# Expert stage of a decoder kernel: rows gathered through an inverted table instead of scattered, router moved into the cross-attention

### What is the reference?

```python
x = _layernorm(x + _L0_xattn_ref(x, ctx_1024, Wq, Wk, Wv, Wo))
probs = softmax(x @ router_w.T)
token_probs, probs_idx = top_k(probs, 2)
gates = sum(token_probs[..., None] * one_hot(probs_idx, 8), axis=-2)
for e in range(8):
    y = gelu(x @ wg_w[e].T + wg_b[e], approximate=False)
    h = y * (x @ w1_w[e].T + w1_b[e])
    acc += (h @ w2_w[e].T + w2_b[e]) * gates[:, e, None]
x = _layernorm(x + acc)
```

### Which lines change?

The router's products move into slots of the cross-attention, batch by batch, and their sums are kept in an SBUF tile `m_lg`; its weights are loaded ahead. There each normed batch is also stored to a DRAM tensor `xd`, in its own order. The scatters, `xs` and the zero fill of `xs` go. In the expert stage VectorE splits each position into block and row (a shift by 7), builds one-hot tables of both in bf16 in four rounds, and TensorE multiplies them in 32 products: the result holds, for each row of each of the 39 blocks, the tile and the row in it where that row of `x` lies. From this GpSimd gathers each block straight from `xd` into its buffer, one indirect transfer for a block. The gates are transposed in four banks, and the bias rounds have banks of their own: three rounds of products run ahead of the table's, the fourth behind them, and two of the four additions come ahead of the first block's transposition. SyncE's weight loads no longer follow the scatter.

```diff
-        xs = nc.dram_tensor("xs", (NBLK * BLK, D), F32, kind="Internal").ap()
+        xd = nc.dram_tensor("xd", (NT * P, D), F32, kind="Internal").ap()
...
-                sp.wait_ge(s["zt"], 1)
-                xsz = xs.rearrange("(p r) d -> p (r d)", p=P)
-                zn = zt.shape[1]
-                for q in range(16):
-                    sp.e.dma_start(xsz[:, q * zn:(q + 1) * zn], zt[:]).then_inc(g["xz"], 16)
...
+                    ("wo", -2, 1), ("res", -2, 1), ("rt", -3, 0)],
...
+                        elif name == "rt":
+                            bank = take(pe, "rt", v, j)
+                            pe.wait_ge(ln["xt"], 4 * (9 + b))
+                            pe.wait_ge(xw["rw"], 16)
+                            for t_ in range(4):
+                                for kk in range(2):
+                                    m_ = pe.e.matmul(bank[:, t_ * 8:t_ * 8 + 8], xT[:, kk, b * S + t_ * P:b * S + t_ * P + P], rt["rw"][:, kk, :],
+                                                     start=kk == 0, stop=kk == 1)
+                            m_.then_inc(s["rt"], 1)
...
+                act.e.dma_start(rt["rw"][:], a["m_rw"]).then_inc(xw["rw"], 16)
...
+                        elif name == "rt":
+                            act.wait_ge(s["rt"], v // 8 + 1)
+                            act.e.activation(rt["lg"][:, v // 8 * 4:v // 8 * 4 + 4, :], ring.bank("rt", v, j)[:, 0:32].rearrange("p (t e) -> p t e", e=8),
+                                             ACT.Copy).then_inc(mx["lg"], 1)
...
+                        elif name == "tp" and j == 1:
+                            b = v // 8
+                            sp.wait_ge(ln["nrm"], 4 * (9 + b))
+                            sp.e.dma_start(xd.rearrange("(t p) d -> p t d", p=P)[:, 4 * b:4 * b + 4, :], x[:, 4 * b:4 * b + 4, :]).then_inc(mx["sc"], 16)
...
+            def half(w, q, n):
+                return w[:].bitcast(BF16)[:, q % 2 * 1024:q % 2 * 1024 + 8 * n]
+            rowb = [half((GB, G)[q // 2], q, P).rearrange("p (i n) -> p i n", i=8) for q in range(4)]
+            blkb = [half((U, H[0])[q // 2], q, 2 * NBLK).rearrange("p (i c n) -> p i c n", i=8, c=2) for q in range(4)]
+            iota = cst[:, 80 + NBLK:80 + NBLK + P]
...
+            bias_banks = ((2, 6), (0, 2), (1, 4), (3, 0))
...
+                if j == 0:
+                    pe.wait_ge(m["b2x"], 2)
                 pe.wait_ge(m["xt"], j)
-                pe.wait_ge(m[f"xb{j % 3}"], 16 * (j // 3 + 1))
+                pe.wait_ge(mx[f"xb{j % 3}"], 16 * (j // 3 + 1))
...
+            def pe_bias(pe, i):
+                q, first = bias_banks[i]
+                for h in range(2):
+                    for t in range(2):
+                        r = pe.e.matmul(one_bank[first + h][:, t * D:(t + 1) * D], gT[:, 4 * q + 2 * h + t, :], b2[:], start=True, stop=True)
+                    r.then_inc(m["b2m"], 1)
...
             def pe_prog(pe):
                 enter(pe, 2)
-                pe.wait_ge(ln["xt"], 4 * 12)
-                pe.wait_ge(m["rw"], 16)
-                pe_router(pe, A[0], rw, 8, m["rt"])
...
                 for q in range(4):
-                    pe_take(pe, a_bias(q, 0))
                     for t in range(4):
-                        r = pe.e.transpose(A[a_bias(q, 0) % 2][0:8, t * P:(t + 1) * P], gates[:, 4 * q + t, :], ident[:])
+                        r = pe.e.transpose(one_bank[2 + q][0:8, t * P:(t + 1) * P], gates[:, 4 * q + t, :], ident[:])
                     r.then_inc(m["gtp"], 1)
-                    pe.wait_ge(m["gT"], q + 1)
-                    for h in range(2):
-                        pe_take(pe, a_bias(q, 1 + h))
-                        bank = A[a_bias(q, 1 + h) % 2]
-                        for t in range(2):
-                            r = pe.e.matmul(bank[:, t * D:(t + 1) * D], gT[:, 4 * q + 2 * h + t, :], b2[:], start=True, stop=True)
-                        r.then_inc(m["b2m"], 1)
+                pe.wait_ge(m["gT"], 4)
+                for i in range(3):
+                    pe_bias(pe, i)
+                for i in range(2 * NT):
+                    pe.wait_ge(m["inv"], i // 8 + 1)
+                    r = pe.e.matmul(A[0][:, 0:2 * NBLK], rowb[i // 8][:, i % 8, :], blkb[i // 8][:, i % 8].rearrange("p c j -> p (c j)"), start=i == 0, stop=i == 2 * NT - 1)
+                r.then_inc(m["im"], 1)
+                pe.wait_ge(m["idx"], 1)
+                pe_bias(pe, 3)
                 pe_turned(pe, 0)
...
-                dve.wait_ge(ln["xt"], 4 * 12)
                 v, nr = dve.e, [0]
 
                 def then(r):
@@ -1500,10 +1520,10 @@
                     r.then_inc(m["chain"], 1)
                     nr[0] += 1
                     dve.wait_ge(m["chain"], nr[0])
-                lg = A[0][:, 0:NT * 8].rearrange("p (t e) -> p t e", e=8)
-                dve.wait_ge(m["rt"], 1)
-                then(v.tensor_reduce(red[:, 0, :], lg, AX.X, ALU.max))
-                v.tensor_tensor(p8, lg, wide(red[:, 0, :], 8), ALU.subtract).then_inc(m["lg"], 1)
+                lg = rt["lg"]
+                dve.wait_ge(mx["lg"], 4)
+                then(v.tensor_reduce(red[:, 0, :], lg[:], AX.X, ALU.max))
+                v.tensor_tensor(p8, lg[:], wide(red[:, 0, :], 8), ALU.subtract).then_inc(m["lg"], 1)
...
+                dve.wait_ge(m["posi"], 1)
+                then(v.tensor_scalar(hii[:], posi[:], 7, None, ALU.logical_shift_right))
+                then(v.tensor_copy(hi2[:], hii[:]))
+                then(v.scalar_tensor_tensor(lo2[:], hi2[:], -float(P), two[:], ALU.mult, ALU.add))
+                for q in range(4):
+                    r = slice(8 * q, 8 * q + 8)
+                    lo8, hi8 = (w[:, 4 * q:4 * q + 4, :].rearrange("p t i -> p (t i)") for w in (lo2, hi2))
+                    v.tensor_tensor(rowb[q], wide(lo8, P), iota.unsqueeze(1).broadcast_to([P, 8, P]), ALU.is_equal)
+                    then(v.tensor_tensor(eqb[q % 2][:], wide(hi8, NBLK), turn.unsqueeze(1).broadcast_to([P, 8, NBLK]), ALU.is_equal))
+                    v.tensor_tensor(blkb[q], eqb[q % 2][:].unsqueeze(2).broadcast_to([P, 8, 2, NBLK]),
+                                    ptc[:, r, :].unsqueeze(3).broadcast_to([P, 8, 2, NBLK]), ALU.mult).then_inc(m["inv"], 1)
+                dve.wait_ge(m["im"], 1)
+                then(v.tensor_copy(idxf[:], A[0][:, NBLK:2 * NBLK]))
+                then(v.scalar_tensor_tensor(idxf[:], A[0][:, 0:NBLK], float(P), idxf[:], ALU.mult, ALU.add))
+                v.tensor_copy(idxi[:], idxf[:]).then_inc(m["idx"], 1)
+                dve.wait_ge(mx["sc"], 16 * NB)
+
+                def bias(i):
+                    q, first = bias_banks[i]
+                    for h in range(2):
+                        xv = x[:, 4 * q + 2 * h:4 * q + 2 * h + 2, :]
+                        dve.wait_ge(m["b2m"], 2 * i + h + 1)
+                        v.tensor_tensor(xv, one_bank[first + h].rearrange("p (t d) -> p t d", t=2), xv, ALU.add).then_inc(m["b2x"], 1)
+
+                def turned(j):
+                    dve.wait_ge(m["xtp"], j + 1)
+                    dve.wait_ge(m["up"], 2 * (j - 1))
+                    v.tensor_copy(XBT[j % 2][:], Xb[:, 0:D].rearrange("p (k n) -> p k n", k=2)).then_inc(m["xt"], 1)
+                for i in range(2):
+                    bias(i)
+                turned(0)
+                for i in range(2, 4):
+                    bias(i)
                 dve.wait_ge(m["gate"], 1)
                 for i in range(2):
                     then(v.tensor_tensor(low[:], pos[:], wide(two[:, :, i], 8), ALU.is_equal))
                     then(v.tensor_tensor(low[:], low[:], gates[:], ALU.mult))
                     then(v.tensor_reduce(gab[:, i, :], low[:], AX.X, ALU.add))
-                dve.wait_ge(mx["sc"], 16 * 32)
-                for q in range(4):
-                    for h in range(2):
-                        xv = x[:, 4 * q + 2 * h:4 * q + 2 * h + 2, :]
-                        dve.wait_ge(m["b2m"], 2 * q + h + 1)
-                        v.tensor_tensor(xv, A[a_bias(q, 1 + h) % 2].rearrange("p (t d) -> p t d", t=2), xv,
-                                        ALU.add).then_inc(m["b2x"], 1)
-
-                def turned(j):
-                    dve.wait_ge(m["xtp"], j + 1)
-                    dve.wait_ge(m["up"], 2 * (j - 1))
-                    v.tensor_copy(XBT[j % 2][:], Xb[:, 0:D].rearrange("p (k n) -> p k n", k=2)).then_inc(m["xt"], 1)
-                turned(0)
...
 
             def pool_prog(pool):
                 enter(pool, 2)
-                pool.wait_ge(ln["xt"], 4 * 12)
                 pool.e.dma_start(wl["qkw"][:], a["l_qkw"].partition_broadcast(P)).then_inc(lw["b"], 16)
                 pool.e.dma_start(wl["bo"][:], a["l_bo"].partition_broadcast(P)).then_inc(lw["b"], 16)
                 pool.e.dma_start(wy["bo"][:], a["y_bo"].partition_broadcast(P)).then_inc(yw["bo"], 16)
-                pool.wait_ge(g["xz"], 16 * 16)
-                pool.wait_ge(m["posi"], 1)
```

(93 more changed lines are left out.)

### Where does the old version spend its time?

One profiled execution on the slowest core, in us unless ns is written; L12 is line 12 of the kernel. 1 busy time (PEld: TensorE's weight loads), 2 busy tenths in 40 slices (PEclk: granted clock), 3 DMA queues, 4 the chain that ended last, 5 costly groups with the idle time before them and its releaser, 6 DMA issues.

```text
span 2922.6 us, 37134 instructions
## 1 busy us (share of the span) xinstructions
PE 2626.0 (90%) x14078; PEld 1525.1 (52%) x14078; DVE 1452.7 (50%) x3178; ACT 1096.0 (37%) x1534; POOL 968.9 (33%) x628
## 2 busy tenths in 40 slices
PE   6787999999999999983799999567999999889997
PEld 3343455555555555543466666345434344458886
DVE  3443555555555555542233333246677766545455
ACT  3543344444444444440112212123476766641111
POOL 4665455555555555573100000231212211110001
PEclk8897999999999999995799999879799999879999
DMA  4001000000000000002899999400000000000000
GB/s 170 9 9 55 13 17 26 12 17 12 26 12 17 12 12 17 6 1 91 316 387 394 391 385 393 163 29 1 25 27 17 17 20 9 13 8 28 22 22 31
DMA packets 65521, 236.08 MB, mean 81 GB/s; under 512 B 17224, under 2 KB 34016, under 8 KB 49472
## 3 DMA queue, kind: packets, MB, share of 16 engines
q1 hardware_dynamic: 59936, 217.05, 19.9%
q0 software_dynamic: 3248, 8.92, 1.0%
q10 hardware_dynamic: 2160, 7.74, 0.7%
HBM read 216.63 MB, written 16.91 MB: 80 GB/s over the span
## 4 chain that ended last, share of the span: by engine, by line
PE 79%; ACT 7%; DVE 6%; issue 5%; POOL 3%; DMA 0%; POOLq 0%; ACTq 0%; DVEq 0%; SPq 0%
PE PS L1395 9%; PE PS L670 8%; PE PS L653 6%; PE PS L700 6%; PE PS L1966 6%; PE PS L1413 5%; PE PS L707 4%; PE PS L1954 4%; ACT y_P L1116 3%; PE PS L1044 3%; PE PS L685 3%; PE PS L1061 2%; PE PS L1027 2%; PE PS L723 2%; PE PS L657 2%
## 5 line engine op out<-in xcount | busy, mean ns | idle before, releaser
L874 POOL TENSOR_TENSOR x_A<-x_A,x_P 128x1024 f32<-128x1024 f32 x192 | 453.7, 2363 | 219.3 <-ACT x_P L760 204.6
L809 DVE CUSTOM_DVE_ANT_0 x_junk<-PS,x_mb 128x512 bf16<-128x512 f32 x512 | 331.0, 685 | 340.9 <-PE PS L685 340.5
L1167 DVE TENSOR_REDUCE y_Mx<-PS 128x1 f32<-128x512 f32 x512 | 326.0, 684 | 125.0 <-PE PS L1061 123.3
L760 ACT ACTIVATE x_P<-PS,x_kb 128x1024 f32<-128x1024 f32 x256 | 271.7, 1112 | 221.7 <-PE PS L657 219.6
L1116 ACT ACTIVATE y_P<-PS 128x1024 f32<-128x1024 f32 x256 | 248.5, 1024 | 129.0 <-PE PS L1044 127.3
L1395 PE MATMUL PS<-m_w,m_xt 128*128 128x512 f32 x624 | 282.5, 596 | 0.6 <-DVE m_xt L1567 0.6
L670 PE MATMUL PS<-x_P,x_V 128*64 128x512 f32 x1024 | 246.1, 602 | 0.0
L653 PE MATMUL PS<-x_Q,x_K 64*128 64x512 f32 x1536 | 227.6, 400 | 0.0
L1966 PE MATMUL PS<-n_xp,n_wp 128*128 128x512 f32 x816 | 211.0, 408 | 4.3 <-POOL n_wp L2082 4.3
L1395 PEld LDWEIGHTS PS<-m_w,m_xt 128*128 128x128 f32 x624 | 116.2, 191 | 116.5 <-issue 114.6
L1966 PEld LDWEIGHTS PS<-n_xp,n_wp 128*128 128x128 f32 x816 | 154.5, 190 | 37.4 <-POOL n_wp L2082 6.0
(11 more groups left out here) (295 smaller groups left out, 4118.1 us busy)
## 6 DMA issues: line engine op xcount, KB each, us to landing
m_w<-in_m_w SPq DMA_DIRECT2D x39, 2048.0 KB, 9.4
m_fb<-in_m_fb SPq DMA_DIRECT2D x39, 1024.0 KB, 11.5
m_v<-in_m_w SPq DMA_DIRECT2D x39, 1024.0 KB, 6.1
x_w<-in_x_w SPq DMA_DIRECT2D x32, 384.0 KB, 3.0
xs<-zt SPq DMA_DIRECT2D x16, 312.0 KB, 9.8
m_xb<-xs SPq DMA_DIRECT2D x39, 128.0 KB, 5.8
ys<-m_yb SPq DMA_DIRECT2D x39, 128.0 KB, 6.0
n_wg<-in_n_w SPq DMA_DIRECT2D x17, 256.0 KB, 2.8
```

The lines of the kernel that those rows point to most:

```text
L760: act.e.activation(Pt[gt % 6][:], PS[:, 2 * i:2 * i + 2, :], ACT.Exp, bias=kb[u // 8 % 2][:, kt:kt + 1], scale=scale).then_inc(s["exp"], 1)
L809: dve.e.tensor_tensor_reduce(junk[j % 2][:], ring.bank("max", v, j), mb[b % 2][:, half * 512:half * 512 + 512], 1.0, -3e38, ALU.add, ALU.m ...
L874: pool.e.tensor_tensor(A[u % 2][:], Pt[(gt - 1) % 6][:] if kt == 1 else A[u % 2][:], Pt[gt % 6][:], ALU.add).then_inc(s["add"], 1)
L1167: dve.e.tensor_reduce(Mx[v % 2][:, h, qt, half:half + 1], ring.bank("max", v, j), AX.X, ALU.max).then_inc(s["red"], 1)
```

### How fast was the old version?

| before | |
|---|---|
| median of 3 executions | 2927.33 us (2919.31 to 2928.35) |
| profiled execution, its own time | 2924.43 us |
| span of the profiled execution | 2922.6 us, mean granted clock 0.934 |
| TensorE busy | 2626.0 us, 90% of the span |
| VectorE / ScalarE / GpSimd busy | 1452.7 / 1096.0 / 968.9 us |
| HBM read / written | 216.63 / 16.91 MB |
| chain that ended last | PE 79%, ACT 7%, DVE 6%, issue 5%, POOL 3% |

### Did it help?

The edit saved 1.2% of the run time.

| | before | after |
|---|---|---|
| median, 4 executions each | 2925.64 us | 2889.16 us (2885.23 to 2890.05) |
| ratio | | 0.9876, 95% interval 0.9857 to 0.9895 |
| profiled execution's span | 2922.6 us | 2886.9 us |

The account below looks back on a forecast made before the run. The prediction took a serial hand-over between two stages that keep TensorE full as the bound. It removed 69.5 us and added 27 us, so 42 us less: 2885 us, between 2873 and 2898.

Parts of the forecast that it names:

- the place: Between cross-attention and experts: 92 us at clock 0.50, with TensorE 35.56 us busy.
- the main cause: Hand-over between the stages: VectorE's wait until the 32 scatters have landed goes, 40.9 us removed.
- its terms: Hand-over: scatter wait 40.9, bias rounds 18.2, router 10.4 us removed; about 11, 4 and 7 us added.
- The price of the table: Hand-over: one-hot work adds about 11 us, 32 products and index cast about 4, first gather with transposition about 7.
- The bias rounds: Hand-over: the serial bias rounds, 18.2 us, leave the path and run beside the table or the gather.
- a small trade: Three quarters of the router leave the hand-over, 10.4 us removed, and cost 5.2 us in the cross-attention at clock 1.00.
- The step that failed: Expert loop: no change to its time was counted in the sum; late gathers were named only as a risk.
- the way to the other side: Expert stage, DMA at 0.99: late gathers losing 2 us in each of 39 blocks give about 2963 us; slower 0.04.

Follow-up runs that it names:

- the kernel with the bias late: The changed kernel with all four rounds of bias products behind the index table instead of three ahead of it; 2892.06 us, ratio 0.9898.

### Why was the prediction right, and what it left out?

The forecast was 2885 us, 42 us less, in a range from 2873 to 2898; measured were 2889.16 us, 36.5 less. The direction, the place and the main cause were right. That the time came so near is in part luck, for misses of opposite sign cancelled in part: the hand-over between the stages shrank by 3.9 us more than its terms, the expert loop behind it grew by 9.9 us that were put at nothing, and the cross-attention ahead of it grew by 9.1 us instead of 5.2, but began 2.4 us earlier, which is within what traces differ.

**The main cause is the wait for the scatters.** The kernel before issued 32 indirect transfers one after the other, one every 1.27 us, between two stages, and VectorE, and with it everything else, stood idle for 40.9 us until they had landed. With 30 of the 32 left out of the kernel before, and nothing else changed, the wait was 2.9 us, the way from the last transposed rows to the first expert product fell from 91.9 to 54.0 us, and the kernel took 2885.8 us instead of 2924.4. That alone is as large as the whole effect. It is a single execution; inside its trace the shorter way is 37.9 us.

**The price of the table was right in sum.** The prediction put 11 us for building the one-hot tables, from a similar comparison of 312 elements in 0.48 us, and 9.6 were measured; 4 us for the products and the cast, measured 1.4, as the products of the earlier rounds run while VectorE builds the next; 7 us for the first gather and its transposition, measured 9.2. Together that is 20.2 us for a forecast of 22.

**The bias rounds leave the path, more by the gather than by the table.** The prediction took out the 18.2 us from the bias to the first product, since the rounds would run beside the table or the gather. With all four rounds of bias products put behind the table, they took 14.0 us there, but the first product came only 6.0 us later after the index cast (15.4 instead of 9.4): the wait for the first gather hides the other 8.

**The router: a small trade, as forecast.** Forecast was 10.4 us off the hand-over, and 5.2 paid in the cross-attention, where TensorE has no time to spare. With the router put back, the hand-over was 9.2 us longer, and the cross-attention, from its first score product to its end, 6.4 to 9.3 us shorter (1017.1 us against 1023.5 to 1026.4 in five traces with the router moved). So the price was put too low, and the move is worth at most some 3 us; in the profiled execution of the kernel after it is worth nothing. A side effect was overlooked: the router before had covered the way of the stage's constants, and without it TensorE waits 2.2 us for them, which makes the way 0.6 us longer.

Together the hand-over fell from 91.9 to 40.5 us, by 51.4. The terms of the prediction make 69.5 us removed less 22 added, that is 47.5. Of the 3.9 us between, 1.8 come from the cheaper table and gather, and 1.8 from a load that the prediction didn't count: before, the router's weights were asked for only when the cross-attention had ended, and the router began 2.64 us after the last transposed rows; loaded ahead, it begins 0.80 us after them. Smaller differences nearly cancel.

**The step that failed is the expert loop, which the prediction took as unchanged.** It grew from 449.3 to 459.2 us: 6.6 us more in which TensorE was idle, and 3.4 us more in which it was busy, at a mean granted clock of 0.99 instead of 1.00. The late gathers were named as the way to the other side, with 2 us for each of 39 blocks; it happened in that direction, but with 0.25 us for a block, and the gathers were not what came late. The DMA engines were at 0.99 already (in the loop's middle they brought 390 GB/s before and 383 after), and what TensorE felt was the other stream: the bias rows `m_fb`, asked for right behind the 2 MB of `m_w`, were what VectorE's addition waited for in 28 of 39 blocks instead of 13, and TensorE's waits behind it rose from 1.2 to 7.7 us. In three traces with gathers of rows that lie apart the loop took 459.2, 458.1 and 456.7 us; in five without, where the block came by a plain load (449.3, 453.7, 452.1 and 451.0) or as a gather of neighbouring rows (452.5), it was shorter every time. In the kernel's middle the gathers' queue took 3.5% of the DMA engines' time, for neighbours or plain loads of the same bytes 2.9% and 2.8%. So among variants of the changed kernel the traces put 4 to 8 us on scattered reads, in a loop that DMA nearly bounds. Some 2 to 3 us over the 449.3 stay without them, and the kernel before with 30 of its scatters left out, which has no gathers, had a loop of 453.7 us: not all of the growth is theirs, and what the rest is stays open. The timed medians back the reading only in part: with plain loads by SyncE the kernel took 2876.3 us and by GpSimd 2884.0, with gathers of neighbours 2887.1, against 2889.2, and the intervals of all three overlap that of the change; only SyncE's four executions were all quicker than those of the change. The trace with neighbours is that of the quickest of its four executions, and the other three took as long as the change. That gathers cost the loop time is thus fairly sure, that it is their scattered addresses and not their form is not shown, and how they slow the engines stays open.

The Trainium skill, page "DMA: Bandwidth & Descriptors", section "SWDGE vs HWDGE vs iDMA", says that each DMA engine takes turns between the queue of GpSimd's transfers and that of the others. The traces show a longer landing of the weights with gathers, `m_fb` 13.5 us instead of 11.6, while no block waited for its gather after the first. But with plain loads of the same 128 KB, which also take GpSimd's queue, `m_fb` landed in 11.7 us. So taking turns doesn't explain the growth by itself.

### What carries over to other kernels?

Here 32 small indirect transfers between two stages cost their number times the 1.27 us of an issue, in full view; a gather for each block, issued while the blocks before it are multiplied, showed only its first one, and paid for the table that had to be built for it. Work moved out of a gap into a full stage is paid there (here 6.4 to 9.3 us for 9.2 won), and what it covered in the gap (the constants' load) comes into sight. To price such a move, read a stretch inside each trace: instants of two traces differed by up to 9 us. Where a stage's DMA engines are as full as TensorE, ask what each transfer costs them, since the bill comes as a late landing of somebody else's data.

### What did the runs show of the hardware that was not expected?

The first gather, 128 rows of 1 KB, took 7.60 us from issue to landing among weights that streamed at the same time, though GpSimd itself was busy for only 1.06 us; the later ones took 6.9 us in the median. The Trainium skill, page "DMA: Bandwidth & Descriptors", section "Anatomy of one DMA", gives a fit of 2.0 us plus the bytes over 436 GB/s; by it 128 KB would land in about 2.3 us, an estimate. The measured figure is three times that, and the traces have no gather alone on the engines to test the fit.

The same program up to the end of the cross-attention ended there between 1328.0 and 1337.0 us in five traces, a spread larger than the router's whole trade. Two thirds of it arise before the first score product. A further 1.5 us or so, an estimate from the first row below (half of 3 us), come from TensorE's clock: in three of the five traces the granted clock fell to 0.50, the lower of its levels (1.2 GHz), for about 3 us right behind the router's third batch, though TensorE was busy all the time. Ahead of the fall it had done that batch, 16 products of 8 columns in 1.95 us. In the other two traces the clock stayed at 1.00 there. Why it fell in some and not in others stays open. The stretch in the kernel after, then in the kernel with the bias late (us, busy us of TensorE, its weight loads, VectorE, ScalarE and GpSimd, granted clock, DMA share, GB/s):

```profile
1148.00:1151.00 3.00, 3.00 (x13) 1.77 (x10) 0.25 (x1) 2.18 (x2) 1.58 (x1) 0.50 0.00 0
```

```profile
1144.40:1147.40 3.00, 3.00 (x16) 1.39 (x12) 1.23 (x3) 2.12 (x2) 1.58 (x1) 1.00 0.01 3
```
